# Tile 3's q and k products among the first weight blocks, and unread products in the router's chain

### What is the reference?

```
x = x + attn(layernorm(x))          # retention with 8 heads
x = x + ffn(layernorm(x))           # one of 8 small experts for the whole sequence

attn:  q, k, v = split(h @ W_qkv)   # 1024, 1024, 2048 columns
       q, k = rotary(q), rotary(k)
       out = (q @ k.T * decay_mask) @ v
       return silu(h @ W_g) * groupnorm(out) @ W_proj
ffn:   z_bn = batchnorm(mean over rows of z)
       probs = softmax(z_bn @ Wr + br); idx = argmax(probs)
       y = relu(z @ W_down[idx] + b_down[idx]) @ W_up[idx] + b_up[idx]
       return y * probs[idx]
```

### What does the change do?

- Tile 3's x is loaded before weight block 2 and no longer after block 7; its normalization and transpose come earlier too.
- Tile 3's q and k products (blocks 0 to 3) are computed after tile 2's blocks 2, 3 and 7. They lie in the space of ggT until they are rotated; tile 1's zT moves to a row of wp_sb, and the small constants from row 14 to row 6.
- Tile 3's rotation stands before tile 1's normalization on VectorE. The rest of tile 3 is written out as its own stage, and the loop begins at tile 4.
- At the end, unread products of 128x512 are put in at six places of the router's chain and the first expert products, and one normalization, norm2(13), goes behind the copy of the sums.

```diff
+FRONT_QK = {2: (0, 1), 3: (2,), 7: (3,)}
...
     for nb in range(NB):
-        order += [(nb, 0), (nb, 1), (nb, 2)]
+        order += [(nb, 0), (nb, 1), (nb, 2)] + [(j, 3) for j in FRONT_QK.get(nb, ())]
...
+    qn3, kn3 = ggT[:, 0:1024], ggT[:, 1024:2048]
...
# GpSimd
             ln1(0)
+            load_first_x(3)
             load_w(2)
...
             load_w(7)
-            load_first_x(3)
+            ln1(3)
             for nb in range(8, NB):
                 load_w(nb)
-            ln1(3)
...
-            E.wait_ge(S["a_mm"], A_SEQ[(11, 0)] + 1)
+            E.wait_ge(S["a_mm"], A_SEQ[(11, 1)] + 1)
             load_wp(3)
...
# TensorE
+                if nb == 2:
+                    tz(3)
+                for j in FRONT_QK.get(nb, ()):
+                    block_qkvg(3, j)
+
+            for p in range(4):
+                block_qkvg(3, 4 + p)
+                outputs(2, p)
+                if p == 1:
+                    tg(0, 0)
+                    tg(0, 1)
+            block_qkvg(3, 8)
+            state(2, 0)
+            tz(4)
+            block_qkvg(3, 9)
+            state(2, 1)
+            tq(3)
+            block_qkvg(3, 10)
+            state(2, 2)
+            state(2, 3)
+            tk(3)
+            block_proj(0, 0)
+            block_proj(0, 1)
+            tg(1, 0)
+            tg(1, 1)
+            scores(3, 0)
+            block_qkvg(3, 11)
+            scores(3, 1)
+            block_proj(1, 0)
+            block_proj(1, 1)
+            tg(2, 0)
+            tg(2, 1)
+            for i in range(4, NT - 1):
...
+            def keep_busy(n):
+                for _ in range(n):
+                    E.matmul(PO[0][:], ident[:], wp_sb[:, 15, 0:512], start=True, stop=True)
...
             E.matmul(PS[:, 8:9], ones, nsum, start=True, stop=True).then_inc(S["zs0_mm"], 1)
+            keep_busy(4)
             E.wait_ge(S["zs0"], 1)
...
             for t in range(4, N_PRE):
                 ty(t)
+                if t % 2 == 1:
+                    keep_busy(2)
+            keep_busy(4)
             E.wait_ge(S["wd_in"], 16)
...
                     if m < 2:
+                        if m == 1:
+                            keep_busy(4)
                         E.wait_ge(S["bum"], m + 1)
...
                     h_mm(g + 1)
+                if g == 0:
+                    keep_busy(5)
# VectorE
+            ln1_stats(3)
+            ln1_apply(3)
             rotq(0)
...
-            ln1_stats(3)
-            ln1_apply(3)
...
             ln1_apply(4)
+            rotq(3)
+            rotk(3)
             gn_apply(1, 0)
...
-            norm2(13)
+            E.wait_ge(S["zs0_mm"], 1)
+            E.tensor_copy(sm[:, 16:25], PS[:, 0:9]).then_inc(S["zs0"], 1)
             E.wait_ge(S["a2r"], NT)
...
-            E.wait_ge(S["zs0_mm"], 1)
-            E.tensor_copy(sm[:, 16:25], PS[:, 0:9]).then_inc(S["zs0"], 1)
+            norm2(13)
# ScalarE, in ev_g
+                if t == 0:
+                    E.wait_ge(S["rot1k"], 4)
...
```

More of the change, by code:

```diff
@@ L29, in a_order @@
     for nb in range(NB):
-        order += [(nb, 0), (nb, 1), (nb, 2)]
+        order += [(nb, 0), (nb, 1), (nb, 2)] + [(j, 3) for j in FRONT_QK.get(nb, ())]
     for i in range(3, NT + 2):
-        if i < NT:
+        if 3 < i < NT:
             order += [(nb, i) for nb in range(4)]
@@ L52, in t_order @@
 def t_order():
-    order = [("z", 0), ("z", 1), ("z", 2), ("q", 0), ("k", 0), ("q", 1), ("k", 1), ("k", 2), ("q", 2),
-             ("z", 3), ("g0", 0), ("g1", 0), ("z", 4), ("q", 3), ("k", 3), ("g0", 1), ("g1", 1),
+    order = [("z", 0), ("z", 1), ("z", 2), ("q", 0), ("z", 3), ("k", 0), ("q", 1), ("k", 1), ("k", 2), ("q", 2),
+             ("g0", 0), ("g1", 0), ("z", 4), ("q", 3), ("k", 3), ("g0", 1), ("g1", 1),
              ("g0", 2), ("g1", 2)]
@@ L121, in build_nc @@
     ident = A("ident", [128, 128], BF16)
-    tri = wp_sb[:, 14, 0:128]
+    tri = wp_sb[:, 6, 0:128]
     cst = A("cst", [128, C_N], F32)
-    ld = wp_sb[:, 14, 128:144].bitcast(F32)
+    ld = wp_sb[:, 6, 128:144].bitcast(F32)
     dneg = A("dneg", [128, 8], F32)
@@ L127, in build_nc @@
     dc = A("dc", [128, 8], F32)
-    ndc = wp_sb[:, 14, 144:160].bitcast(F32)
+    ndc = wp_sb[:, 6, 144:160].bitcast(F32)
     nhalf = A("nhalf", [128, 8], F32)
@@ L145, in build_nc @@
     cB = A("cB", [128, 8], F32)
-    ct = wp_sb[:, 14, 160:176].bitcast(F32)
+    ct = wp_sb[:, 6, 160:176].bitcast(F32)
     sm = mask[:, 128:168]
@@ L158, in build_nc @@
     tab0 = wp_sb[:, 0:2, :].rearrange("p k n -> p (k n)")
-    qn0, kn0, qn1, kn1, kr0, zT0 = [wp_sb[:, r, :] for r in (2, 3, 4, 5, 7, 15)]
+    qn0, kn0, qn1, kn1, kr0, zT1, zT0 = [wp_sb[:, r, :] for r in (2, 3, 4, 5, 7, 14, 15)]
+    qn3, kn3 = ggT[:, 0:1024], ggT[:, 1024:2048]
     v0 = wp_sb[:, 8:10, :].rearrange("p k n -> p (k n)")
@@ L166, in zT_of @@
     def zT_of(t):
-        return zT0 if t == 0 else zT[t % 2][:]
+        return (zT0, zT1)[t] if t < 2 else zT[t % 2][:]
     def qn_of(t):
-        return (qn0, qn1)[t] if t < 2 else qn[:]
+        return {0: qn0, 1: qn1, 3: qn3}.get(t, qn[:])
     def kn_of(t):
-        return (kn0, kn1)[t] if t < 2 else kn[:]
+        return {0: kn0, 1: kn1, 3: kn3}.get(t, kn[:])
     def kr_of(t):
@@ L467, in _ @@
             E.wait_ge(S["kv_mm"], 4)
+            E.wait_ge(S["mask"], 8)
+            E.wait_ge(S["bnr"], 1)
             load_wp(1)
@@ L471, in _ @@
             E.wait_ge(S["gg"], 2)
-            E.wait_ge(S["a_mm"], A_SEQ[(11, 0)] + 1)
-            E.wait_ge(S["mask"], 8)
+            E.wait_ge(S["a_mm"], A_SEQ[(11, 1)] + 1)
             load_wp(3)
@@ L666, in _ @@
                 elif nb == 11:
-                    tz(3)
                     state(1, 2)
@@ L688, in _ @@
                     scores(2, 1)
-            for i in range(3, NT - 1):
+                if nb == 2:
[30 more added lines that the diff above has]
+            for i in range(4, NT - 1):
                 for nb in range(4):
@@ L692, in _ @@
                     outputs(i - 1, nb)
[L693 to L698, removed]
+                block_proj(i - 2, 0)
+                block_proj(i - 2, 1)
                 for nb in range(4, 8):
@@ L701, in _ @@
                     state(i - 1, nb - 4)
-                if i + 1 < PZ:
-                    tz(i + 1)
                 block_qkvg(i, 8)
-                if i < PQK:
-                    tq(i)
                 block_qkvg(i, 9)
-                if i < PQK:
-                    tk(i)
                 block_qkvg(i, 10)
[L711 to L715, removed]
                 scores(i, 0)
@@ L718, in _ @@
                 scores(i, 1)
[L719 to L723, removed]
             i = NT - 1
@@ L1241, in ev_zT @@
                 E.wait_ge(S["tz_mm"], t + 1)
-                if t >= 3:
+                if t >= 4:
                     E.wait_ge(S["a_mm"], A_SEQ[(11, t - 2)] + 1)
@@ L1273, in ev_block @@
                 if nb < 4:
-                    if t > 2 and nb % 2 == 0:
+                    if t > 3 and nb % 2 == 0:
                         E.wait_ge(S["qr" if nb == 0 else "kr"], t)
@@ L1334, in _ @@
                     ev_qT(2)
-                elif nb == 11:
-                    ev_zT(3)
                 ev_block(2, nb)
@@ L1347, in _ @@
                     ev_o(1, 1)
-            for i in range(3, NT - 1):
+                if nb == 2:
+                    ev_zT(3)
+                for j in FRONT_QK.get(nb, ()):
+                    ev_block(3, j)
+            for p in range(4):
+                ev_block(3, 4 + p)
+                ev_o(2, p)
+                if p == 1:
+                    ev_g(0, 0)
+                    ev_g(0, 1)
+            ev_block(3, 8)
+            ev_zT(4)
+            ev_block(3, 9)
+            ev_qT(3)
+            ev_block(3, 10)
+            ev_kT(3)
+            ev_g(1, 0)
+            ev_g(1, 1)
+            ev_block(3, 11)
+            ev_g(2, 0)
+            ev_g(2, 1)
+            for i in range(4, NT - 1):
                 for nb in range(4):
@@ L1351, in _ @@
                     ev_o(i - 1, nb)
[L1352 to L1355, removed]
+                for nb in range(4, NB):
                     ev_block(i, nb)
[L1357 to L1372, removed]
             i = NT - 1
```

### What does the profiler show before the change?

The page is one execution under the profiler, slowest core; times in us unless marked ns, Lnnn a source line. Parts: engine busy times, 40 slices in busy tenths (PEclk is TensorE's granted clock), DMA queues, the critical chain, the costliest instruction groups (busy, mean ns, idle before and its releaser), DMA issues.

```text
span 1112.9 us, 20008 instructions; the slowest of 8 cores (1108.6 to 1112.9 us)
## 1 busy us (share of the span) xinstructions
PE 1061.9 (95%) x5934; PEld 547.3 (49%) x5934; DVE 738.0 (66%) x1834; ACT 403.8 (36%) x736; POOL 178.7 (16%) x267
## 2 busy tenths in 40 slices
PE   3879998999999999999999999999999999999795
PEld 1335554444455545544444554555444455455673
DVE  3345666676776666676767766666777777667676
ACT  2344433333333333333233333333333333337673
POOL 5011101111111111011111111111111111111240
PEclk9999999999999999999999999999999999999788
DMA  9999433454543433344444334343444443339478
GB/s 180 188 184 164 86 102 79 105 105 105 105 88 93 95 73 90 92 99 105 105 105 99 88 92 88 80 96 86 105 105 105 105 98 85 75 88 324 158 293 313
DMA packets 171815, 134.35 MB, mean 121 GB/s; under 512 B 146110, under 2 KB 146238, under 8 KB 169664
## 3 DMA queue, kind: packets, MB, share of 16 engines
q1 hardware_dynamic: 167904, 112.49, 40.2%
q0 software_dynamic: 3376, 20.46, 10.5%
q10 hardware_dynamic: 432, 0.14, 0.1%
HBM read 82.98 MB, written 31.46 MB: 103 GB/s over the span
## 4 chain that ended last, share of the span: by engine, by line
PE 87%; DMA 7%; DVE 2%; issue 1%; POOL 1%; DVEq 0%; ACT 0%; POOLq 0%; ACTq 0%
PE PA L528 55%; PE PA L548 18%; DMA w_sb<-wqkvg 6%; PE PO L624 2%; PE PO L610 2%; PE PO L613 2%; PE PS L597 1%; PE PT L584 1%; PE PA L801 1%; PE PA L821 1%; PE PT L558 1%; PE PO L821 1%; PE PS L801 1%; DMA x<-x 0%; POOL grs L415 0%
## 5 line engine op out<-in xcount | busy, mean ns | idle before, releaser
L528 PE MATMUL PA<-w_sb,zT 128*128 128x512 bf16 x2976 | 695.4, 380 | 3.2 <-DVE x L946 1.9
L528 PEld LDWEIGHTS PA<-w_sb,zT 128*128 128x128 bf16 x2976 | 288.4, 98 | 295.3 <-issue 6.8
L548 PE MATMUL PA<-wp_sb,aog 128*128 128x512 bf16 x992 | 219.3, 379 | 0.0
L1282 ACT ACTIVATE v_sb<-PA,dneg 128x256 bf16<-128x256 f32 x124 | 58.9, 475 | 331.2 <-PE PA L528 331.2
L988 DVE TENSOR_TENSOR sT<-PS,mask 128x512 bf16<-128x512 f32 x64 | 44.2, 691 | 172.8 <-PE PS L597 172.8
L548 PEld LDWEIGHTS PA<-wp_sb,aog 128*128 128x128 bf16 x992 | 97.0, 98 | 110.6
L1289 ACT ACTIVATE gate<-PA 128x512 bf16<-128x512 f32 x124 | 74.1, 597 | 141.3 <-PE PA L528 141.3
L916 DVE BATCH_NORM_STATS2 gst<-aog 128x6 f32<-128x256 bf16 x120 | 51.1, 426 | 80.5 <-ACT aog L1300 80.5
L981 DVE SCALAR_TENSOR_TENSOR U<-U,dc,PO 128x256 bf16<-128x256 bf16 x240 | 99.3, 475 | 2.0 <-PE PO L624 1.7
L1300 ACT ACTIVATE aog<-PO 128x512 bf16<-128x512 f32 x120 | 70.8, 592 | 0.8 <-PE PO L613 0.8
L931 DVE TENSOR_SCALAR aog<-aog,gmv,grs 128x256 bf16<-128x256 bf16 x240 | 64.1, 340 | 1.7 <-POOL grs L415 1.7
(11 more groups left out here) (255 smaller groups left out, 958.1 us busy)
## 6 DMA issues: line engine op xcount, KB each, us to landing
x<-x SPq DMA_DIRECT2D x29, 512.0 KB, 4.1
xp<-x SPq DMA_DIRECT2D x28, 512.0 KB, 2.9
w_sb<-wqkvg POOLq DMA_DIRECT2D x12, 1024.0 KB, 41.5
w_sb<-xp SPq DMA_DIRECT2D x24, 512.0 KB, 13.2
out<-w_sb SPq DMA_DIRECT2D x24, 512.0 KB, 4.2
tabq<-tabs SPq DMA_DIRECT2D x29, 256.0 KB, 3.2
tabk<-tabs SPq DMA_DIRECT2D x29, 256.0 KB, 3.4
wp_sb<-wproj POOLq DMA_DIRECT2D x4, 1024.0 KB, 15.3
```

The source lines that it names most:

```text
L528: mm = E.matmul(PA[n % 3][:], zT_of(t)[:, k * 128:(k + 1) * 128], w_sb[:, nb, k, :], start=(k == 0), stop=(k == KF - 1))
L548: mm = E.matmul(PA[n % 3][:], g, wp_sb[:, vt, h * 512:(h + 1) * 512], start=(vt == 0), stop=(vt == 15))
L1282: E.activation(v_of(t)[:, h * 256:(h + 1) * 256], PA[n % 3][:, 0:256], AF.Copy, scale=dneg[:, h:h + 1])
```

### What were the times without the change?

| | before |
|---|---|
| median of 3 runs | 1110.51 us (1110.01 to 1111.89) |
| the profiled execution | 1114.45 us, span of its slowest core 1112.9 us |
| spans of the 8 cores | 1108.6 to 1112.9 us, granted clock 0.982 to 0.987 |
| busy share of the span | TensorE 95%, VectorE 66%, ScalarE 36%, GpSimd 16% |
| 80 to 90 us | granted TensorE clock 0.75 |
| 110 to 130 us | TensorE busy 19.15 of 20 us, VectorE 18.76 |
| 120 to 130 us, 130 to 140 us | DMA engines' busy share 0.42, then 0.00; 1.00 to 1.02 from 80 to 120 us |
| 130 to 140 us | VectorE busy 1.09 of 10 us |
| 1040 to 1050, 1050 to 1060, 1060 to 1070 us | granted TensorE clock 0.62, 0.72, 0.77; 1.00 from 1070 to 1100 us |
| 1070 to 1100 us | DMA engines' busy share 0.91 to 1.02 |

### What was expected?

Bounds assumed: weight-block arrival, then TensorE at the front; the router's chain, then stores at the end. 1110.5 - 8.4 (front) - 2.0 (end) = 1100.1 us; predicted 1100 us, range 1095.5 to 1105.

### Did it help?

The edit saved 0.94% of the run time.

| | before | changed |
|---|---|---|
| median | 1110.85 us (1110.01 to 1111.89) | 1099.79 us (1099.06 to 1102.34) |
| ratio | | 0.9906, 95% interval 0.9891 to 0.9921 |
| the profiled execution | 1114.45 us | 1102.34 us |
| spans of the 8 cores in it | 1108.6 to 1112.9 us | 1093.2 to 1100.8 us |
| granted clock | 0.982 to 0.987 | 0.988 to 0.994 |

The account below looks back on a forecast made before the run.

Parts of the forecast that it names:

- the front: Start of the kernel to the end of the tile loop: filled waits and a steadier clock, less losses, save 8.4 us.
- the end: Router's chain at the kernel's end: the moved normalization and the unread products together save 2 us.
- four blocks of 6.9 us fit into the waits: TensorE before blocks 4 and 8: idle 7.8 us, which holds tile 3's four product blocks, 6.9 us.
- near 80 us: TensorE at block 8: reached at about this time as before, with 6.9 us less work left.
- less about 1 us for the projection weights: Up to the end of the tile loop: gain kept except about 1 us, for projection weights and a VectorE 94% busy.
- The clock behind block 8: First two blocks after the 4.36 us wait: without it the clock should not fall, giving back 2.5 us.
- moving one normalization of 0.81 us takes that much out: Router's chain at the end: putting one normalization behind the copy shortens the chain by its 0.81 us.
- the unread products keep part of the clock: Router's 16 small products, 3.54 us against 1.90 us before the clock fell: unread products may keep part of this.
- The way to slower: Rotations and ScalarE's wait delay tiles 2 to 4 by 12 us, unread products the chain by 1 us: 1113 us; slower 0.03.

### Why was the prediction right in its sum and wrong in its terms?

1100.1 us were forecast and 1099.8 us measured. The sum is right by luck, because two wrong terms cancel: the front was put at 8.4 us and is worth about 4.8, the end was put at 2 us and is worth about 5.9. The main cause of the measured 11.1 us is therefore not one thing: about half is the end of the kernel, about half the front. With the front's change alone the kernel ran at 0.9957 of the kernel before (interval 0.9942 to 0.9971), with the end's alone at 0.9942 (0.9922 to 0.9962); neither interval holds the forecast of its term (8.4 us would be 0.9924, 2 us 0.9982), and which of the two is larger is not settled.

**The front: four blocks of 6.9 us fit into the waits.** Right. TensorE's waits for weight blocks fell from 8.9 to 1.4 us (mean of the cores, the two kernels that differ only in the front), and block 8 began at 79.15 us with all four blocks done, where "near 80 us" was forecast. But part of what TensorE gains there is lost again before tile 0's projection. The step that was mis-sized is "less about 1 us for the projection weights", which, with a full VectorE, stood for all losses behind the blocks. TensorE now reaches tile 0's projection before its weights, and waits 0.6 to 1.8 us in one execution on one chip, 1.4 to 3.4 us in two kernels with the same front on another. A second wait was not foreseen: tile 3's q products follow their transpose at once, and wait 1.4 us for ScalarE's copy of zT. Per core that makes 7.5 - 1.4 - 1.2 = 4.9 us, and with 1.4 us of clock (below) 6.3 us; the start of tile 0's projection came 6.25 us earlier. With the four blocks put behind block 11, so that nothing fills the waits, the projection started 4.05 us later than with them in the waits. And when block 11 was put ahead of the projection, the wait for the weights went to 0.2 us on most cores, but 1.9 us appeared before tile 1's projection, and the time did not fall. The wait for the weights is in part the change's own doing: GpSimd issues their last load only after TensorE has transposed tile 0's gated output, and the change puts these transposes one block later, so that the load began at 110.33 us instead of 109.22 us while the projection moved 6.25 us forward. Whether earlier transposes would bring the weights earlier was not run; the DMA engines are busy without a break until 120 us (share 0.9 to 1.1 from 110 to 120 us).

**The clock behind block 8: 2.5 us.** The mechanism is right, the size was not. The 3.57 and 2.36 us were read from the slowest core of an execution that took 1114.45 us, 3.9 us over the median of 1110.5. In a later execution with the same front, six cores lost 1.5 to 3.0 us behind that wait and two lost nothing, 1.4 us in the mean. And the fall did not vanish everywhere: the changed kernel lost 1.5 to 1.7 us behind the new hole before block 2, on four of eight cores in one execution and on one in another.

**From the projection to the time.** The 6.25 us at the projection and the 4.8 us in the time (0.9957 of 1113.4 us with the front alone; on a second chip 1104.94 - 1100.16 us between the end alone and the whole change) are no contradiction, and the slowest core does not explain them. In the two executions that were traced the median core's whole span is shorter by 6.15 us, so what the front gains at the projection is kept to the end; but over all executions of these two kernels the median core gains 5.2 us and the slowest one 5.1 us. The traced pair was a wide one. What the slowest core does set is the spread: in the changed kernel's profiled execution core 6 lost the clock twice, behind block 2's wait (5.28 instead of 3.61 us) and behind the projection weights' (8.75 instead of 7.07), and ended 4.3 us behind the next. In the other executions of the same kernel the slowest core is 1.6 to 4.1 us above the median one; which core it is changes. That such clock falls make up this spread everywhere was not tested.

**The end: "moving one normalization of 0.81 us takes that much out".** Too small, and for another reason. With only the order of that normalization and the copy of the sums changed (no unread products) the kernel went from 1108.94 to 1106.29 us; the intervals just overlap, but the stretch from the first small product to the first expert product fell from 19.9 to 17.8 us in the median core. The normalization's own 0.81 us was not in the chain: it ended 0.41 us before GpSimd's power, for which VectorE then waited. What came out is 1.49 us before the second group of small products, the same on all eight cores: the power took 0.55 us instead of 1.09 us, and the copy, which stood behind VectorE's wait for the power though it does not need it, now stands ahead, so that the products follow the power after 0.14 us instead of 1.09 us. The Trainium skill, SBUF — State Buffer, section "Who interferes with whom", says that GpSimd shares an SBUF port pair with VectorE and is blocked while a VectorE instruction such as a tensor_scalar in a two-port mode holds it; the two durations agree with this, though no run here tells the port from another cause.

**The end: the unread products keep part of the clock.** Right about the clock, but the gain lies elsewhere and is larger, since the prediction looked only at the small products and not at the expert products behind them. Without the unread products the granted clock from 1040 to 1050 us was 0.69 (mean of the cores); with them, in the changed kernel and in the one with block 11 moved, it was 1.00. From its first expert product to the end the median core needed 57.0 to 57.8 us in the three kernels without them and 54.6 to 55.3 us in the five with them, and from 1050 to 1060 us the stores moved 232 against 340 GB/s on the slowest core of one kernel of each kind. On one chip that is 1.7 us there and 0.3 us before the first expert product, 2.0 us; the times of those two kernels differ by 2.9 us, but they differ in the place of block 11 too. In the small products themselves no gain is shown: their 16 matmuls took 1.9 us on some cores, but still 2.9 to 3.3 us on three or four of the eight; without the unread products three cores had 1.9 us as well. The Trainium skill, TensorE: Matmul & The Clock Gate, section "Part 1: The HAM clock gate", says that the default state is throttled and that activity releases it; the products nobody reads bear this out (0.69 without them, 1.00 with them).

**The way to slower** (the rotations and the wait for them delaying tiles 2 to 4, and the unread products delaying the chain by 1 us) did not come: TensorE's waits for VectorE are the same after as before (1.9, 1.4 and 0.8 us), and with the unread products the second group of small products follows the power after 0.20 us instead of 0.14 us.

### What carries over to other kernels?

Work moved into a wait is worth its own time only until the next arrival downstream: before counting the blocks, look at when the next load lands (here the projection weights, with the DMA engines full until 120 us), and at what in the kernel starts that load, and subtract from there. On a serial chain, look for a step that stands behind a wait it does not need (here the copy of the sums), and for an engine's step that slows while another engine works beside it; a step's own length says little about what moving it is worth. And do not take the terms of a sum from one core of one execution: here that execution lay 3.9 us over the median, and a right sum hid two wrong terms.

### What was not expected of the hardware?

The clock fell behind waits of quite different length: core 6 of the changed kernel lost it behind 2.41 us at the projection (8.75 us for the 32 matmuls), while with the front's change alone a core that waited 2.76 us at the same place did not (7.07 us). GpSimd's power of one column took twice as long, 1.09 against 0.55 us, while VectorE normalized a tile. And with the same front the projection weights arrive at different times on two chips: TensorE met them near 126 us on one and 123 us on the other, with the kernel before at 1113.4 and 1110.8 us.
